# First batch of a fused edge-filter, mixer and sign-weight MLP kernel: second norm tile by tile, end tokens as one-column products, small constants and weight pieces moved

**Profiler page.** How to read it: one execution, slowest core, us unless ns; L and a number is a source line. 1 busy time by engine, 2 the same in 40 slices (tenths; PEclk the granted TensorE clock), 3 DMA queues, 4 the chain that set the end, 5 groups by cost and what they waited for, 6 DMA issues and landing times.

```text
span 339.2 us, 6000 instructions
## 1 busy us (share of the span) xinstructions
PE 332.2 (98%) x2214; PEld 237.3 (70%) x2214; DVE 268.7 (79%) x590; ACT 155.9 (46%) x276; POOL 29.4 (9%) x47
## 2 busy tenths in 40 slices
PE   8899999999999999999999999999999999999996
PEld 7667575786676866787666866777666876777665
DVE  5977799979997999889998899979998875625122
ACT  4488766258504663158513664057522645034110
POOL 5301010030001100101001100101001100000000
PEclk9999999999999999999999999999999999999999
DMA  7940023002400123001500123001200010001001
GB/s 213 315 131 0 1 64 102 2 1 64 143 0 2 42 64 102 2 0 42 164 0 0 34 68 102 0 0 42 71 2 0 2 40 2 0 1 42 0 2 40
DMA packets 15660, 16.14 MB, mean 48 GB/s; under 512 B 2375, under 2 KB 13859, under 8 KB 15639
## 3 DMA queue, kind: packets, MB, share of 16 engines
q1 hardware_dynamic: 15092, 15.51, 14.6%
q10 hardware_dynamic: 547, 0.35, 0.4%
HBM read 9.96 MB, written 2.73 MB: 37 GB/s over the span
## 4 chain that ended last, share of the span: by engine, by line
PE 89%; DVE 6%; issue 3%; POOL 1%; ACT 1%; POOLq 0%; DVEq 0%; ACTq 0%
PE psQ L1264 23%; PE psQ L1265 22%; PE psQ L1322 7%; PE psA L1189 5%; PE psB L1189 5%; PE psB L1257 5%; PE psA L1161 2%; PE psQ L1333 2%; PE psB L1196 2%; PE psQ L1273 2%; PE psA L1247 2%; PE psQ L1178 2%; PE psB L1200 1%; PE psQ L1175 1%; PE psB L1265 1%
## 5 line engine op out<-in xcount | busy, mean ns | idle before, releaser
L1264 PE MATMUL psQ<-r0h,w 128*128 128x333 f16 x512 | 145.7, 304 | 0.0
L1265 PE MATMUL psQ<-r0l,w 128*128 128x333 f16 x512 | 145.7, 304 | 0.0
L528 ACT ACTIVATE r<-psQ 128x666 f16<-128x666 f32 x32 | 23.2, 724 | 104.2 <-PE psQ L1265 104.2
L1264 PEld LDWEIGHTS psQ<-r0h,w 128*128 128x128 f16 x512 | 49.5, 97 | 26.2 <-issue 3.2
L733 DVE SCALAR_TENSOR_TENSOR edge<-gray,taps,edge 128x512 f32<-128x512 f32 x96 | 67.1, 745 | 0.2
L1265 PEld LDWEIGHTS psQ<-r0l,w 128*128 128x128 f16 x512 | 49.5, 97 | 23.2
L930 DVE SCALAR_TENSOR_TENSOR r<-psQ,r 128x666 f16<-128x666 f32 x32 | 27.3, 852 | 30.8 <-ACT r L528 30.8
L432 POOL TENSOR_TENSOR rs<-var,neg_half 128x3 f32<-128x3 f32 x8 | 9.9, 1242 | 201.4 <-DVE var L904 201.4
L1322 PE MATMUL psQ<-w,r 128*128 128x256 f16 x224 | 26.9, 272 | 0.0
L1322 PEld LDWEIGHTS psQ<-w,r 128*128 128x128 f16 x224 | 21.6, 98 | 2.9
L930 DVE SCALAR_TENSOR_TENSOR r0l<-psQ,r0h 128x666 f16<-128x666 f32 x24 | 19.8, 846 | 3.3 <-ACT r0h L528 3.3
(11 more groups left out here) (165 smaller groups left out, 484.5 us busy)
## 6 DMA issues: line engine op xcount, KB each, us to landing
img<-in_x_dram SPq DMA_DIRECT2D x7, 768.0 KB, 4.8
gray<-gray SPq DMA_DIRECT2D x12, 225.8 KB
out_dram<-outb SPq DMA_DIRECT2D x7, 256.0 KB
k_raw<-in_L_ffn_k_dram SPq DMA_DIRECT2D x1, 1024.0 KB, 6.8
w_in<-in_w_pack_dram SPq DMA_DIRECT2D x1, 704.0 KB, 8.3
h<-in_txt_dram SPq DMA_DIRECT2D x8, 77.0 KB
out_dram<-outb SPq DMA_DIRECT2D x7, 77.0 KB
img<-in_x_dram SPq DMA_DIRECT2D x4, 128.0 KB, 3.0
```

The source lines that it names most:

```text
L528: act_fn(dst[:, 2 * q:2 * q + 2, 0:S], src[:, :, 0:S], ACT.Relu).then_inc(done.sem, 1)
L1264: mm(dst, lhs, high[:, k, 0:S], start=first, stop=False)
L1265: return mm(dst, lhs, low[:, k, 0:S], start=False, stop=last)
```

**Timings so far.**

| | before |
|---|---|
| median of 3 runs | 341.34 us |
| the profiled execution | 340.96 us, span 339.2 us |
| TensorE products busy | 332.2 us (98%) |
| VectorE busy | 268.7 us (79%) |
| ScalarE busy | 155.9 us (46%) |
| GpSimd busy | 29.4 us (9%) |
| chain that ended last | PE 89%, DVE 6%, issue 3%, POOL 1%, ACT 1% |
| granted TensorE clock | 1.0 |

**Task.**

```python
gray = einsum('bchw,c->bhw', x, w)
h = concatenate([abs(conv(gray, scharr)).sum(1) / 2, txt], axis=1)
# mixer on layernorm(h), with a residual inside and one outside
n  = (xn - mu) * rsqrt(var + eps) * ln_g + ln_b
m  = depthwise_conv3_over_tokens(n, mix_w, zero padding) + mix_b
u, xs = tanh(m @ Wi + bi), tanh(m @ Wsin + bsin)
dec, sel, g = sigmoid(m @ Wd + bd), sigmoid(m @ Wsel + bsel), sigmoid(m @ Wg + bg)
state[t] = dec[t] * state[t-1] + (1 - dec[t]) * xs[t]
y  = sel * state @ Wso + bso
h  = h + xn + (g * y + (1 - g) * u) @ Wout + bout
# MLP on layernorm(h), s0, s1, s2 are scalars
h  = h + s2 * (relu(s1 * (relu(s0 * [x2, -x2] @ k0) * 2) @ k1) * 2) @ k2
```

**Modification.** The second norm of batch 0 goes tile by tile: per tile its statistics, variance, power on GpSimd, bias and scaling, in the order 0, 1, 2 in place of one pass over all three in the order 2, 0, 1. The middle tap of the first and last token no longer takes two one-column ScalarE operations per feature half; TensorE makes four one-column products of the normalized tiles with a column of the identity, and VectorE scales and shifts them in two small operations. The constants `sgn` and `w1_aff` move ahead in VectorE's list, between the grey image and the first statistics; a piece of `w0` moves from between the two normalized tiles to behind them, another ahead of the second norm's statistics; the residual rows move behind the mixing taps. On TensorE one residual product moves ahead of the first gate product. In the first step the grey image of batch 2 and one edge initialisation come earlier.

```diff
@@ gpsimd
-            rsqrt2(0)
+            for t in range(NT):
+                pool.wait_ge(first_var2, t + 1)
+                nc.gpsimd.tensor_tensor(rs2[:, t:t + 1], var2[:, t:t + 1], neg_half[:, 0:1], ALU.pow).then_inc(first_rs2, 1)
@@ scalar, first_step
+                edge_first(2, 0, 0, edge_init.sem, edge[0])
                 w1_convert(7, NH)
                 normalize(1, 1)
-                for c in range(2):
-                    edge_first(2, 0, c, edge_init.sem, edge[c])
+                edge_first(2, 0, 1, edge_init.sem, edge[1])
@@ scalar, middle_tap_first
-                for end, at in enumerate((0, S - 1)):
-                    act_fn(mixT[:, f, at:at + 1], A[:, f, at:at + 1], ACT.Identity,
-                           scale=mix_scale[:, f, 1:2], bias=end_bias[:, f, end:end + 1]).then_inc(first_mid, 1)
@@ vector
+            def end_taps_first():
+                dve.wait_ge(mid_const, 8)
+                dve.wait_ge(pe_ends, 1)
+                ends = Bk[:, 0, 0:2 * NF].rearrange("p (f e) -> p f e", f=NF)
+                V.tensor_tensor(end_tokens[:], ends, mix_scale[:, :, 1:2].to_broadcast([P, NF, 2]), ALU.mult).then_inc(first_ends, 1)
+                dve.wait_ge(first_ends, 1)
+                V.tensor_tensor(mixT[:, :, 0:S:S - 1], end_tokens[:], end_bias[:], ALU.add).then_inc(first_ends, 1)
@@ vector, first batch: the order of the list
             tokens_first(0, 0)
-            tile_variance_first(0)
+            tile_stats_first(0)
+            tile_moments_first(0)
             tile_bias_first(2)
-            ... sgn, w1_aff (now before, between the grey image and tile 2's statistics)
             tokens_first(0, 1)
-            tile_variance_first(1)
+            tile_stats_first(1)
+            tile_bias_first(0)
+            tile_moments_first(1)
+            normalize_first(0)
             V.tensor_scalar(var1[:, 0], mom1[:, :, 1], EPS, None, ALU.add).then_inc(first_var, 1)
-            tile_bias_first(0)
-            normalize_first(0)
+            tile_bias_first(1)
+            normalize_first(1)
+            end_taps_first()
+            V.tensor_tensor(s_mag[:], s_in, sgn[:], ALU.mult).then_inc(mag_set, 1)
             dve.wait_ge(ld_k[0], 16)
             w0_part(0, 0)
-            tile_bias_first(1)
-            normalize_first(1)
-            V.tensor_tensor(s_mag[:], s_in, sgn[:], ALU.mult).then_inc(mag_set, 1)
-            row_bias_first()
-            residual_rows(1)
             for f in range(NF):
                 mix_taps_first(f)
-            residual_rows(2)
-            residual_rows(0)
+            row_bias_first()
+            for t in (1, 2, 0):
+                residual_rows(t)
...
-            norm2_stats_first()
-            moments(0, ln2, st2, mom2)
-            norm2_variance(0)
...
             w0_part(1, 1)
-            norm2_bias(0)
-            normalize2_first()
+            norm2_stats_first(0)
+            norm2_stats_first(1)
+            norm2_variance_first(0)
+            norm2_stats_first(2)
+            norm2_variance_first(1)
+            norm2_variance_first(2)
+            for t in range(2):
+                norm2_bias_first(t)
+                normalize2_first(t)
+            norm2_bias_first(2)
...
+            gray_green(2, 0)
             x2_low(0)
             tokens_first(1, 0)
+            gray_blue(2, 0)
             first_step()
@@ tensor
+            def end_tokens_first():
+                for f in range(NF):
+                    for end, (rows, t, at) in enumerate(((P, 0, 0), (TXT, 2, TXT - 1))):
+                        last = mm(Bk[:, 0, 2 * f + end:2 * f + end + 1], norm[0:rows, t, f * P:(f + 1) * P],
+                                  ident[0:rows, at:at + 1], start=True, stop=True)
+                last.then_inc(pe_ends, 1)
...
             pe.wait_ge(first_norm, 1)
+            end_tokens_first()
             transpose_tile(norm, 0)
...
-            g_inputs(0, (0,))
             pe.wait_ge(first_abs, 5)
             residual_product(1, True)
+            g_inputs(0, (0,))
...
-            for t in RESIDUAL_ORDER:
+            for t in range(NT):
                 output_product(t, 1)
...
-            wait(pe, norm2_ok, 0, NT)
-            transpose_tile(norm2, 2)
             for t in range(2):
                 pe.wait_ge(first_norm2, t + 1)
-                transpose_tile(norm2, t, pe_t2 if t else None)
+                transpose_tile(norm2, t)
+            wait(pe, norm2_ok, 0, NT)
+            transpose_tile(norm2, 2, pe_t2)
```

More of the change, by code:

```diff
@@ L118, in early_fusion_kernel @@
         end_bias = sb("end_bias", [P, NF, 2])
+        end_tokens = sb("end_tokens", [P, NF, 2])
         col_bsin = col("bsin_bd")[0:SD]
@@ L246, in early_fusion_kernel @@
         first_mid = sem("first_mid")
+        pe_ends = sem("pe_ends")
+        first_ends = sem("first_ends")
+        first_stats2 = sem("first_stats2")
+        first_mom2 = sem("first_mom2")
+        first_var2 = sem("first_var2")
+        first_rs2 = sem("first_rs2")
+        first_nmr2 = sem("first_nmr2")
         first_mix = sem("first_mix")
@@ L282, in early_fusion_kernel @@
         h1_ok = sig("h1_ok", NT)
-        ln2 = sig("ln2", NT + 7)
+        ln2 = sig("ln2", NT + 7, start=-NT - 7)
         x2l_ok = sig("x2l_ok", NF)
@@ L290, in early_fusion_kernel @@
         pow1 = sig("pow1", 2, start=-2)
-        pow2 = sig("pow2", 1)
+        pow2 = sig("pow2", 1, start=-1)
         pe_t1 = sig("pe_t1", NF)
@@ L621, in keep_first_residual @@
                 act.wait_ge(h1_clear, 1)
-                for k, t in enumerate(RESIDUAL_ORDER):
+                for t in range(NT):
                     rows = P if t < 2 else TXT
-                    wait(act, ln2, 0, k + 1)
+                    act.wait_ge(first_stats2, t + 1)
                     act_fn(h1[0:rows, 0, t], FIRST_OUT[t][0:rows], ACT.Identity,
@@ L628, in normalize2_text_first @@
             def normalize2_text_first():
-                wait(act, ln2, 0, NT + 7)
+                act.wait_ge(first_nmr2, NT)
                 act_fn(norm2[:, 2], FIRST_OUT[2], ACT.Identity, scale=rs2[:, 2:3], bias=nmr2[:, 2:3]).then_inc(norm2_ok.sem, NT)
@@ L659, in _ @@
             w1_convert(0, 1)
-            act.wait_ge(mid_const, 8)
+            act.wait_ge(mid_const, 7)
             for f in range(NF):
@@ L791, in residual_bias, with tile_stats_first @@
                 V.tensor_scalar(rs1p[:], rs1[:, 0], 1.0, None, ALU.add).then_inc(ln1.sem, 1)
-            def tile_variance_first(t):
-                k = FIRST_TILES.index(t)
+            def tile_stats_first(t):
                 if t == 2:
@@ L800, in tile_variance_first, with tile_moments_first @@
                 V.bn_stats(st1[:, t], h0[:, t]).then_inc(first_stats, 1)
+            def tile_moments_first(t):
+                k = FIRST_TILES.index(t)
                 dve.wait_ge(first_stats, k + 1)
@@ L829, in residual_rows @@
                                        ALU.mult, ALU.add).then_inc(res_ok.sem, 1)
+            def end_taps_first():
[5 more added lines that the diff above has]
+                V.tensor_tensor(mixT[:, :, 0:S:S - 1], end_tokens[:], end_bias[:], ALU.add).then_inc(first_ends, 1)
             def mix_taps_first(f):
-                dve.wait_ge(first_mid, 3 * (f + 1))
+                dve.wait_ge(first_ends, 2)
+                dve.wait_ge(first_mid, f + 1)
                 V.scalar_tensor_tensor(mixT[:, f, 1:S], A[:, f, 0:S - 1], mix_scale[:, f, 0:1], mixT[:, f, 1:S],
@@ L895, in norm2_stats, with norm2_stats_first, norm2_variance_first, norm2_bias_first @@
                     V.bn_stats(st2[:, t], h1[:, par, t]).then_inc(ln2.sem, 1)
[L897 to L901, removed]
+            def norm2_stats_first(t):
+                wait(dve, pe_out, 0, t + 1)
+                V.bn_stats(st2[:, t], FIRST_OUT[t]).then_inc(first_stats2, 1)
+            def norm2_variance_first(t):
+                dve.wait_ge(first_stats2, t + 1)
+                V.bn_aggr(mom2[:, t], st2[:, t]).then_inc(first_mom2, 1)
+                dve.wait_ge(first_mom2, t + 1)
+                V.tensor_scalar(var2[:, t:t + 1], mom2[:, t, 1:2], EPS, None, ALU.add).then_inc(first_var2, 1)
+            def norm2_bias_first(t):
+                dve.wait_ge(first_rs2, t + 1)
+                V.scalar_tensor_tensor(nmr2[:, t:t + 1], mom2[:, t, 0:1], -1.0, rs2[:, t:t + 1],
+                                       ALU.mult, ALU.mult).then_inc(first_nmr2, 1)
             def norm2_variance(n):
@@ L908, in norm2_bias, with normalize2_first @@
                 V.scalar_tensor_tensor(nmr2[:], mom2[:, :, 0], -1.0, rs2[:], ALU.mult, ALU.mult).then_inc(ln2.sem, 1)
[L910 to L915, removed]
+            def normalize2_first(t):
+                dve.wait_ge(first_nmr2, t + 1)
+                wait(dve, h1_ok, 0, t + 1)
+                V.tensor_scalar(norm2[:, t], FIRST_OUT[t], rs2[:, t:t + 1], nmr2[:, t:t + 1],
+                                ALU.mult, ALU.add).then_inc(first_norm2, 1)
             def w0_part(f, half):
```

(20 more changed lines are left out.)

**Outcome.** Change in run time: -0.38%.

The changed kernel takes 340.16 us (median of 7 runs, 339.82 to 340.41) against 341.45 us (340.9 to 341.86): a ratio of 0.9962 with a 95% interval of 0.995 to 0.9973, so 0.9 to 1.7 us less. The profiled execution took 340.16 us, its span 338.4 us.

The account below looks back on a forecast made before the run. The prediction took batch 0's start as bound by a chain leaving TensorE twice, with TensorE dense otherwise. Gains of about 0.95, 0.35 and 0.2 us sum to 1.5 us; forecast 339.9 us, allowing for losses, range 339.2 to 340.9 us.

Parts of the forecast that it names:

- Constants off the chain: First norm of batch 0: sgn and w1_aff, on the chain from 13.51 to 14.04 us, leave it, 0.53 us.
- The piece of w0: First norm of batch 0: this piece, 0.60 us, leaves the chain; reordered, the second image tile is normalized about 0.95 us sooner.
- End tokens as products: Ahead of the second tile's transposes: eight passes cost TensorE 0.8 to 1.0 us; ScalarE hands back about 0.5 of 0.59 us.
- First stretch: Batch 0, from filtered tokens to the first mixer product at 19.89 us: that product comes about 0.95 us sooner.
- Residual rows moved behind the taps: First batch on VectorE: these rows should fit in its waits before the scan; no size given.
- Second norm: To the first MLP product at 36.60 us: about 0.35 us gained, statistics starting later, text tile's bias ending the chain through ScalarE.
- Entry of layer 2: First step: earlier grey work and one statistic less ahead of the second low half give 0.2 us there.
- TensorE runs densely behind the second norm: Between and behind the two stretches TensorE runs densely, so what they lose should reach the end.

Follow-up runs that it names:

- second comparison: The changed kernel, unchanged, measured again beside the kernel before in one set of runs: 339.99 us against 341.47 us.

**Why the prediction was right, and which of its steps failed.**

The kernel is 1.3 us faster (341.45 to 340.16 us), where 339.9 us was forecast with a range of 339.2 to 340.9. The main cause is that TensorE waits less for VectorE, and at the second norm for ScalarE behind it, at three places of the start: by stage times that repeated in two profiles, 0.73 us less up to the first mixer product, 0.56 us less through the second norm, and 0.31 to 0.33 us less at the taps of the second batch (batch 1), 1.6 us in all. Behind them both kernels take the same 283.00 us to the last products, so what the start gained reached the end.

- **Constants off the chain, forecast 0.53 us: held.** With sgn and w1_aff alone put back, the stretch from VectorE's first constant (mix_scale) to the first mixer product took 10.50 us in place of 10.02. In the changed kernel they run before the first image tile's filtered tokens arrive, and those start 3.01 us behind mix_scale in both kernels.
- **The piece of w0, forecast as 0.60 us that leaves the chain: failed.** Only 0.08 us came of it: the scalings of the two image tiles start 1.12 us apart before, 1.04 after and 1.12 again with the old order put back, as VectorE now waits 0.36 us there for GpSimd's power. Nor is the second tile the last thing waited for, as the forecast took it. It is ready at 17.01 us, but TensorE's own list (eight passes, transposes, a filter product) reaches its transposes at 17.62. What counts is the first tile, 0.74 us sooner. With the constants, the piece of w0 and the order of that tile's bias all put back, its scaling began 0.72 us later, ahead of the w0 piece in the list; the constants are 0.47 of that, and the bias and scaling of that tile, moved ahead of later steps, the other 0.25. How much of the 0.25 reaches the first mixer product is not shown, as the clock fell in that profile.
- **End tokens as products, forecast 0.8 to 1.0 us of TensorE against 0.5 us of ScalarE: held.** The eight passes took 0.91 us from first issue to the transposes behind them. With the end tokens back on ScalarE the stretch took 10.17 us in place of 10.02, so the exchange is worth 0.15 us.
- **First stretch, forecast 0.95 us: 0.73.** The second image tile was scaled 0.82 us sooner, not 0.95, and its transposes ended 0.32 us sooner, not 0.45; ScalarE's two operations gave back their 0.5 us, and 0.08 us went between ScalarE's tap and VectorE's. The term that was sized wrong is the piece of w0.
- **Residual rows moved behind the taps: no cost, as forecast.** From the first mixer product to the filter products behind the mixer both kernels take 11.65 us. The residual product moved ahead of a gate product, which the forecast left out, lies in the same stretch and cost nothing either.
- **Second norm, forecast 0.35 us: 0.56.** The cause was right: with the one-pass norm put back, the stretch from the first mixer to the first MLP product took 16.71 us, exactly as before the change, in place of 16.15. Two steps were not. The statistics did not start later behind the moved w0 piece, but 10.99 us behind the first mixer product in both kernels. And the text tile does not end the chain through ScalarE: from 20.04 to 35.50 us the chain of the changed kernel is TensorE's own list, and its transposes follow the filter products without a wait. So the whole wait ahead of the transposes, 0.39 us in its row before, went. The first power starts 12.20 us behind the first mixer product, not 13.02, and text as the last tile ends at 15.02 us where the second image tile ended the norm at 15.54.
- **Entry of layer 2, forecast 0.2 us: nothing.** From the first MLP product to layer 2 both take 4.89 us, and neither timeline marks a wait of TensorE for another engine ahead of layer 2's first product. VectorE was free sooner but then waited 0.22 us for ScalarE, which converts a piece of w1 (1.23 us) ahead of the second of four pieces of layer 1's output.
- **"TensorE runs densely behind the second norm": failed, in the change's favour.** In the kernel before, the weight loads waited 0.6 us for the second half of batch 1's taps inside a group of four passes, and the timeline merged this into the group's 1.61 us, where the changed kernel takes 1.28. Ahead of those taps VectorE had the grey image of batch 2 and three edge pieces of 0.7 us, two of which now follow them. With the old order of the first step put back, the stretch from the first MLP product to the first selection product took 16.12 us in place of 15.79; which piece of that order counts is not shown.

So 0.95, 0.35 and 0.2 were forecast and 0.73, 0.56, 0 and 0.33 came. The sum of 1.5 us lies close to 1.6 by luck: two gains came smaller than forecast, one larger, and one was not forecast at all. Why the medians gave 1.29 and, in a second comparison, 1.48 us is not settled: the landing of the first image, ahead of everything that was changed, moved by 0.9 us between profiled executions, enough to hide the rest.

**What to carry to other kernels.**

Ask which tile the next engine waits for first and what its own list holds behind that one: time cut from a later tile is only worth what that list doesn't cover. Small constants with dependent steps are cheap in a gap and cost half a microsecond on a chain. A row with too long a time for its number of passes hides a wait, so ask for that row's own view and what its weight loads waited for before calling an engine dense.

**What the runs showed of the hardware.**

TensorE's clock fell in part of the executions of some of these kernels, for a few microseconds of the start. In one profile, with the constants, the piece of w0 and the bias order put back, TensorE waited 1.26 us for the first normalized tile and ran its next products at full clock for some 0.6 us; then the granted clock was 0.63 in the microsecond from 17 us, 0.50 (the level of 1.2 GHz) up to 20 us, and 1.0 (2.4 GHz) again from 21 us on, having risen within the microsecond before (0.66). Over the span such an execution shows a mean of 0.995. It came in 8 of 36 executions of the kernel before in the two sets of runs that list each clock (342.12 to 342.5 us, where those at 1.0 lie between 340.98 and 341.78), and in 4 of 10 each of the two variants with the constants put back (341.31 to 341.92 us against 339.95 to 340.75). In the profiles of these kernels TensorE waits 1.00 to 1.27 us for that tile. It came in none of 33 executions of the changed kernel and of those variants where the wait is 0.53 or 0.54 us. The wait alone does not decide, as profiles with 1.27 and 1.00 us also ran at full clock. The seven executions of before in the first comparison, 340.9 to 341.86 us, lie below those with the lower clock, so the measured gain does not come from it. Whether the change removes these falls is not shown: the 14 executions of the kernel before in the second set had none either.

A product with one column to move was not cheaper than one with many: the eight passes took 0.114 us each (0.91 / 8), and their weight loads fill the same stretch (eight in 0.97 us), where six transposes with 128 or 78 columns to move took about 0.1 each (from 45.65 us to the next product at 46.23). The Trainium skill, in "TensorE: Matmul & The Clock Gate", section "LDWEIGHTS (loading the stationary operand)", says that the time of a weight load goes by its columns and not by its rows. The trace agrees: the loads for the end tokens, four with 128 rows and four with 77, all took 186 to 192 ns. Columns alone do not set it, though: the loads of the transposes, also 128 columns wide, took 138 to 145 ns.
